# x loads shared by two issuing engines, adjacency issued amid them, and another order of values, packs and compares in a graph-attention kernel

## The diff under test

SyncE no longer issues all ten x loads: loads 3, 5, 7 and 9 are issued by ScalarE once load 0 has landed. GpSimd issues the adjacency loads from the third on when x load 6 has landed (before: load 8). The early signs on ScalarE and the negated scores on VectorE are placed elsewhere, the first values are scaled in another way, pack 1 goes ahead of the first product, product 2 ahead of compare 5. VectorE compares one map in units 4 to 9 (before: two in units 4, 5, 7 and 8); in the second pass it compares two maps in 12 units (before: 15). The casts of ScalarE stand one unit later, and the steps that end the first pass stand at every second unit.

```diff
@@ -57,6 +57,7 @@
     TURN_AT = 3
     XLOADS = [512, 512, 1024, 1024, 1024, 1024, 1024, 1024, 512, 512]
     X_AHEAD = 4
+    X_SCALAR = (3, 5, 7, 9)
     S_EARLY = 14
     S_BATCHES = {1: (0, 2), 13: (2, 14), 15: (14, 16)}
     DCOLS = ROW + HEADS
@@ -68,30 +69,32 @@
     PIECE = BANK
     NEGATED_EARLY = 2
     EARLY_COMPARES = ((3, 0, 0), (4, 0, 1), (5, 1, 0), (6, 1, 1), (7, 2, 0), (8, 2, 1), (10, 3, 0), (12, 3, 1))
-    EARLY_SIGNS = ((3, 0), (5, 0), (7, 1), (9, 1), (12, 2), (15, 2), (15, 3), (15, 3))
+    EARLY_SIGNS = ((3, 0), (5, 0), (7, 1), (9, 1), (11, 2), (13, 2), (15, 3), (15, 3))
     FIRST_PACK = 9
     EARLY_UNITS = 4
     LEAD = 2
     CLOSE_TO = 9
     ADJ_X = 3
-    ADJ_REST = 8
+    ADJ_REST = 6
     ADJ_FIRST = 2
     ADJ_HALF = UNITS // 2
     WEIGHTS_AT = 10
     SUMS_AT = 3
-    HIGH_AT = 1
+    HIGH_AT = 2
     EARLY_SIGNED = 4
     FIRST_ENDS = 7
     ENDS_AT = 4
-    KEEP_WARM = (14, 6, 22)
+    KEEP_WARM = (14, 6, 26)
     GROUPS = [(0, 2), (2, 2), (4, 2), (6, 1), (7, 1)]
 
     def vector_pairs(k):
         if k < EARLY_UNITS:
             return PAIRS[:2]
+        if k < 10:
+            return PAIRS[:1]
         if k < UNITS:
             return PAIRS[:2] if k % 3 else PAIRS[:1]
-        return PAIRS[:2] if k >= UNITS + 12 and k % 4 else PAIRS[:1]
+        return PAIRS[:2] if k >= UNITS + 14 and k % 3 else PAIRS[:1]
 
     def scalar_pairs(k):
         return [p for p in PAIRS if p not in vector_pairs(k)]
@@ -262,7 +265,8 @@
         def _(sp):
             sp.dma_start(att_in[:, :], att_cols).then_inc(att_loaded, 16)
             for i in range(len(XLOADS)):
-                sp.dma_start(x_all[:, starts[i]:starts[i + 1]], xT[:, starts[i]:starts[i + 1]]).then_inc(x_loaded[i], 16)
+                if i not in X_SCALAR:
+                    sp.dma_start(x_all[:, starts[i]:starts[i + 1]], xT[:, starts[i]:starts[i + 1]]).then_inc(x_loaded[i], 16)
             sp.wait_ge(drows_copied, 1)
             sp.dma_start(d_spread, d_rows[:, :]).then_inc(drows_stored, 16)
             sp.wait_ge(drows_stored, 16)
@@ -387,6 +391,10 @@
         @block.scalar
         def _(act):
             act.dma_start(w_in[:, :, :], weights).then_inc(w_loaded, 16)
+
+            act.wait_ge(x_loaded[0], 16)
+            for i in X_SCALAR:
+                act.dma_start(x_all[:, starts[i]:starts[i + 1]], xT[:, starts[i]:starts[i + 1]]).then_inc(x_loaded[i], 16)
 
             act.wait_ge(consts_ready, 1)
             nc.scalar.activation(warm[:, 1:2], ident[:, 0:1], ACT.Exp)
@@ -593,12 +601,11 @@
                     nc.vector.tensor_reduce(mx[:, HEADS:HEADS + 1], x_top[:, :], axis=AX.X, op=ALU.max)
 
             dve.wait_ge(s_copied, len(S_BATCHES))
-            negate_s(EARLY_UNITS * UT, TILES, 0)
-            negate_s(0, TILES, 1).then_inc(negated, 1)
             dve.wait_ge(mxT_ready, 1)
             dve.wait_ge(scale_ready, 1)
             link(nc.vector.tensor_reduce(mx_top[:, :], ps[0:MAXIMA, 0, 0:P], axis=AX.X, op=ALU.max))
             nc.vector.tensor_scalar(mx_diag[:, :], mx_scale[:, :], mx_top[:, :], None, ALU.mult).then_inc(diag_ready, 1)
+            negate_s(EARLY_UNITS * UT, TILES, 0).then_inc(negated, 1)
             dve.wait_ge(mxa_ready, 1)
 
             def shift(maxima, t0, t1, passes):
@@ -615,12 +622,11 @@
 
             dve.wait_ge(ones_set, 1)
             dve.wait_ge(exps_ready, 2)
+            link(nc.vector.tensor_scalar(e12[:, 0:QC, :], e12[:, 0:QC, :], hscale[:, :], None, ALU.mult))
             for u in range(FIRST_UNITS):
                 pairs = slice(u * QU, (u + 1) * QU)
-                for k in range(2):
-                    last = nc.vector.scalar_tensor_tensor(fbuf[:, 0, pairs, k, :], hq[:, pairs, :], hscale[:, :],
-                                                          e12[:, pairs, k].unsqueeze(2).to_broadcast([P, QU, VW]), ALU.mult, ALU.mult)
-                last.then_inc(first_f, 1)
+                nc.vector.tensor_tensor(fbuf[:, 0, pairs, :, :], hq[:, pairs, :].unsqueeze(2).to_broadcast([P, QU, 2, VW]),
+                                        e12[:, pairs, :].unsqueeze(3).to_broadcast([P, QU, 2, VW]), ALU.mult).then_inc(first_f, 1)
 
             def first_low_parts(u):
                 tiles = slice(u * UT, (u + 1) * UT)
@@ -658,6 +664,7 @@
                     dve.wait_ge(units_done, k - NMASK + 1)
                 if k == UNITS:
                     dve.wait_ge(dbc_loaded, 16)
+                    dve.wait_ge(negated, 3)
                 compare(k, vector_pairs(k)).then_inc(compared, 1)
 
             everything = slice(0, BLKS)
@@ -693,21 +700,22 @@
                     last = nc.vector.tensor_tensor(y[:, :, 0:HP * FO], y[:, :, 0:HP * FO], x_res[:, :, 0:HP * FO], ALU.add)
                 last.then_inc(first_end, 1)
 
+            pack_unit(1)
             dve.wait_ge(exps_ready, 4)
             nc.vector.tensor_scalar(e12[:, QC:SC, :], e12[:, QC:SC, :], hscale[:, :], None, ALU.mult).then_inc(exps_scaled, 1)
             dve.wait_ge(exps_scaled, 1)
             product(0)
-            dve.wait_ge(negated, 2)
-            pack_unit(1)
             low_parts(0)
             pack_unit(2)
             product(1)
             pack_unit(3)
+            dve.wait_ge(negated, 2)
             compare_unit(4)
             low_parts(1)
             pack_unit(4)
+            product(2)
             compare_unit(5)
-            product(2)
+            negate_s(0, TILES, 1).then_inc(negated, 1)
 
             for k in range(5, TOTAL):
                 if k <= CLOSE_TO:
@@ -724,8 +732,9 @@
                     if n + 1 < PASSES * VCHUNKS:
                         product(n + 1)
                 pack_unit(k)
-                if 0 <= k - UNITS - ENDS_AT < FIRST_ENDS:
-                    end_first_pass(k - UNITS - ENDS_AT)
+                at, odd = divmod(k - UNITS - ENDS_AT, 2)
+                if not odd and 0 <= at < FIRST_ENDS:
+                    end_first_pass(at)
 
             done = [0]
             done_of = [0] * len(GROUPS)
```

## The computation

```python
h_prime = (x @ weight.T).reshape(n, heads, f_out)
alpha_src = jnp.sum(h_prime * att_src, axis=-1)
alpha_dst = jnp.sum(h_prime * att_dst, axis=-1)
C = alpha_src[None, :, :] + alpha_dst[:, None, :]
adj_t = adj_matrix.T[..., None]
tau = adj_t * jnp.exp(jnp.maximum(0.2 * C, C))
tau_sum = jnp.sum(tau, axis=1, keepdims=True)
att_weights = tau / tau_sum
z = jnp.einsum('mnh,nhf->mhf', adj_t * att_weights, h_prime)
x = layernorm(x + z.reshape(n, heads * f_out) + bias)
```

## The kernel as it stood

| what | value |
|---|---|
| time, median of 3 runs | 247.14 us (246.17 to 247.45) |
| the profiled execution's own time | 246.69 us |
| its span, slowest of 8 cores | 244.9 us (238.7 to 244.9) |
| PE busy | 212.8 us (87%) |
| DVE busy | 214.1 us (87%) |
| ACT busy | 192.4 us (79%) |
| POOL busy | 30.1 us (12%) |
| mean granted TensorE clock of that core | 0.959 of full speed |

### One profiled run, no edit

The page is one execution under the profiler, slowest core; times in us unless marked ns, Lnnn a source line. Parts: engine busy times, 40 slices in busy tenths (PEclk is TensorE's granted clock), DMA queues, the critical chain, the costliest instruction groups (busy, mean ns, idle before and its releaser), DMA issues.

```text
span 244.9 us, 7318 instructions; the slowest of 8 cores (238.7 to 244.9 us)
## 1 busy us (share of the span) xinstructions
PE 212.8 (87%) x3288; PEld 206.2 (84%) x3288; DVE 214.1 (87%) x290; ACT 192.4 (79%) x218; POOL 30.1 (12%) x58
## 2 busy tenths in 40 slices
PE   1999859997599999889799998798999999979940
PEld 1678759997599999889799998798999999979930
DVE  2559969979999997988989799999999999993883
ACT  2389757399999999788699999999999999601330
POOL 2010997000000000000000060000000000000221
PEclk9999976999799999999999999999999999997995
DMA  5999999999999999999975120202020202000010
GB/s 120 262 273 124 76 69 78 79 84 86 84 178 116 78 84 86 85 88 83 88 67 117 29 47 1 47 3 48 0 47 3 47 3 44 3 3 1 24 45 22
DMA packets 9856, 17.27 MB, mean 71 GB/s; under 512 B 1088, under 2 KB 3424, under 8 KB 9696
## 3 DMA queue, kind: packets, MB, share of 16 engines
q0 software_dynamic: 5616, 10.28, 47.5%
q1 hardware_dynamic: 4064, 6.38, 9.7%
q10 hardware_dynamic: 144, 0.13, 0.2%
HBM read 39.52 MB, written 0.54 MB: 164 GB/s over the span
## 4 chain that ended last, share of the span: by engine, by line
DVE 54%; issue 14%; PE 4%; DMA 3%; another core or an unknown queue 2%; ACT 2%; POOL 1%; POOLq 0%; DVEq 0%
DVE mask L534 21%; DVE mask L552 18%; DVE fbuf L651 6%; DVE vals L643 5%; DMA vals<-fbuf 3%; PE ps L363 3%; PE ps L359 2%; ACT mask L397 1%; POOL rstd L895 1%; DVE hp L671 0%; ACT vals L441 0%; DVE stats L809 0%; DVE hp L680 0%; DVE hp L675 0%
## 5 line engine op out<-in xcount | busy, mean ns | idle before, releaser
L363 PE MATMUL ps<-vals,mask 128*128 128x132 f16 x2048 | 186.6, 223 | 0.0
L363 PEld LDWEIGHTS ps<-vals,mask 128*128 128x128 fp8e4 x2048 | 162.5, 98 | 0.0
L397 ACT ACTIVATE mask<-d_bc,s_all 128x1024 fp8e4<-128x1024 f32 x154 | 162.0, 1149 | 0.0
L359 PE MATMUL ps<-vals,adj_low 128*128 128x132 f16 x512 | 93.2, 225 | 7.3 <-DVE mask L552 7.3
L359 PE MATMUL ps<-vals,x_all 128*128 128x132 f16 x512 | 91.6, 223 | 5.3 <-DVE mask L552 5.2
L534 DVE TENSOR_SCALAR mask<-d_bc,neg_s 128x1024 fp8e4<-128x1024 f32 x102 | 73.3, 762 | 0.8 <-ACT hp L414 0.6
L359 PEld LDWEIGHTS ps<-vals,adj_low 128*128 128x128 fp8e4 x512 | 50.6, 99 | 8.3 <-DVE mask L552 4.4
L359 PEld LDWEIGHTS ps<-vals,x_all 128*128 128x128 fp8e4 x512 | 49.7, 97 | 6.9 <-DVE mask L552 5.1
L552 DVE SCALAR_TENSOR_TENSOR mask<-mask,x_all 128x2048 int32<-128x2048 int32 (+1 forms) x18 | 36.6, 2042 | 5.0 <-DMA x_all<-in_adj 5.0
L552 DVE SCALAR_TENSOR_TENSOR mask<-mask,adj_low 128x2048 int32<-128x2048 int32 (+1 forms) x20 | 37.1, 1855 | 1.2 <-ACT mask L397 1.2
L884 POOL DMA_DIRECT2D vals<-fbuf x7 | 3.7, 534 | 153.6 <-DVE fbuf L651 143.2
(11 more groups left out here) (89 smaller groups left out, 71.7 us busy)
## 6 DMA issues: line engine op xcount, KB each, us to landing
adj_low<-in_adj POOLq DMA_DIRECT2D x16, 256.0 KB, 22.3
x_all<-in_adj POOLq DMA_DIRECT2D x16, 256.0 KB, 68.6
x_all<-in_xT SPq DMA_DIRECT2D x6, 512.0 KB, 10.6
vals<-fbuf POOLq DMA_DIRECT2D x7, 264.0 KB, 2.9
x_all<-in_xT SPq DMA_DIRECT2D x4, 256.0 KB, 11.7
d_bc<-d_spread SPq DMA_DIRECT2D x1, 1024.0 KB, 12.1
x_res<-in_x_own SPq DMA_DIRECT2D x1, 512.0 KB, 7.5
out<-y SPq DMA_DIRECT2D x3, 128.0 KB, 1.8
```

Of the source, the lines that this page charges most:

```text
L359: nc.tensor.matmul(ps[:, b, HP * 2 * PW:SETS * 2 * PW].rearrange("p (l h v) -> p l h v", l=2, h=HP), adj_unit(u)[:, j, m], v.rearrange("p ...
L363: last = nc.tensor.matmul(ps[:, b, h * 2 * PW:(h + 1) * 2 * PW].rearrange("p (l w) -> p l w", l=2), mask_of(k, j, h)[:, m], v[:, :, h * PW ...
L397: return nc.scalar.activation(mask_of(k, j, h), d_bc[:, i * HP + h, :], ACT.Sign, bias=s_all[:, at:at + 1], saturate=False)
```

## Timing with the edit

Change in run time: -1.1%.

The changed kernel takes 244.01 us (median of 4 runs, 242.99 to 244.39) against 246.65 us for the kernel before beside it (4 runs, 245.90 to 247.45). The ratio is 0.9886, with a 95% interval from 0.9838 to 0.9934: about 2.6 us less. The profiled execution took 244.15 us, with a span of 242.4 us on its slowest core, number 6 (before: 244.9 us on core 4). Some executions of several of these kernels ran slower, most of them with two to four cores at a granted clock near 0.86, and the times and ratios here are those of the others.

What follows compares the result with a forecast made beforehand. It took the adjacency's DMA to bound the kernel until about 123 us and VectorE's last compares and packs the second pass. 2.1 + 0.6 = 2.7 us turned 247.1 into 244.4 us, 8 times in 10 between 240.8 and 247.9 us.

Steps and rivals of the forecast that it cites:

- the sum of 2.7 us: Whole kernel: 2.1 us from the second pass plus 0.6 us from the adjacency, so 247.1 becomes 244.4 us.
- Three compares fewer in the second pass: Second pass: the vector units lose three compares, two of them 1.40 us in the chain; 3 x 0.70 = 2.1 us.
- the rival that the forecast named: Second pass: last packs wait for ScalarE's three more signs, 3.4 us, adjacency gains nothing: 248.4 us; slower given 0.14.
- An earlier adjacency: First pass: earlier issue mostly reorders the same bytes; 0.6 us estimated, about half of VectorE's 1.06 us wait.
- A sooner start of the loop: Kernel start: GpSimd's earlier issue removes VectorE's 1.06 us wait for the fill, and TensorE starts sooner; little gain by itself.
- The first pass's gain is taken back by the adjacency: First pass, units 4 to 8: four compares to ScalarE free 3.0 us of VectorE; by 98 us the adjacency takes this back.

## Looking back

### Why the prediction came out right in time, and which of its steps did not

The main cause of the 2.6 us is the second pass's shares. That one line, changed alone in the kernel before, gave 241.81 us where the kernel before took 244.6 us beside it, a ratio of 0.9885 (0.9848 to 0.9923); the whole change gave 0.9886 (0.9838 to 0.9934). Everything else gave 0.9956 (0.9923 to 0.9989), and without the spreading of the steps that end the first pass 0.9969 (0.9934 to 1.0003). That the sum of 2.7 us came so near the measured 2.6 us is luck in part: of its two terms one fell short and the other brought nothing, and what filled the gap was not in it.

- **Three compares fewer in the second pass, forecast 2.1 us: right in mechanism, less in the mean core, more on the slowest.** VectorE runs almost without waits from the end of the first pass to the last pack, so what is taken from it there shortens the run. Over all eight cores VectorE's busy time in that stretch fell from 87.54 to 85.62 us, 1.9 us, but the stretch only from 88.14 to 86.80 us, 1.3 us. The other 0.6 us went into waits: in the profile after, VectorE waits 0.5 to 1.0 us at 165 to 171 us for ScalarE's signs on all eight cores, where before four cores had such a wait (0.2 to 1.0 us, at 154 to 158 us). That is the rival that the forecast named, that the signs given to ScalarE would make VectorE wait for it, at a smaller size and not at the end: after the change the chain that ended last runs through 31.2 us of ScalarE's signs on every core, from 139.60 to 170.90 us on the slowest, and then through VectorE again. Before, 18.7 us of them stood in it on five of the eight.
- **The term that made up for it was not in the forecast.** Before, TensorE waited three times for the last packs on every core (0.33, 0.61 and 0.61 us), and on two of the eight its granted clock then fell. On the slowest one it was 0.53 in the mean from 222 to 225 us, nearly all of it the lower of the two levels, 1.2 GHz, and 1.3 us more lay between the last pack and the tail. After the change TensorE waits once, 0.61 us, and the clock stays at 1.00 there. In the profiles of the three kernels with the new shares no core of 24 shows the long gap (all 2.75 us); in the three with the old ones and the whole adjacency, 7 of 24 do (4.0 to 4.4 us), and on all seven the clock fell within 0.8 us of the third wait. The waits are not all of it, since 17 cores had the same three and kept the clock; no run changes them alone. Since the time is that of the slowest core, a loss on some cores can weigh in full: on the slowest core before, the fall cost 1.3 us there and 0.3 us in the tail, of 2.4 us between the slowest cores of the two profiles. The Trainium skill, in "TensorE: Matmul & The Clock Gate", section "Part 1: The HAM clock gate (the "warmup" mystery)", says that the array is throttled by default and that activity releases it, between 2.4 and 1.2 GHz; the trace agrees, with a granted clock of 0.53 over 3 us after the waits, in which TensorE was busy throughout, and 1.00 again from 225 us.
- **An earlier adjacency, forecast 0.6 us: wrong.** Of the adjacency's loads the third and later ones were issued at 17.57 us instead of 24.33, but the first two, which wait for an x load that ScalarE now issues, at 17.57 instead of 11.63. The pack that waits for it last started at 124.08 us on the slowest core, 123.52 before, and the first pass's last pack ended at 130.90 us instead of 130.28 in the mean core. With the loads alone put back as before, the ratio was 0.9876 (0.9830 to 0.9922), no worse than the whole change. The forecast had said itself that the DMA engines are busy from 6 us on; half of a wait on VectorE was no measure for what they would save. The Trainium skill, in "DMA: Bandwidth & Descriptors", section "Issuing engines are not separate DMA queues", says that DMAs of different issuing engines end up on the same 16 DMA engines and interleave, so that issuing from several saves issue time only. The trace agrees in that the first pass's end stayed within 0.3 us whether the loads were shared or not. Issue time was not saved here either: all ten x loads had been issued by 7.88 us before, on core 4, and by 10.11 us after, on core 6.
- **A sooner start of the loop: wrong in sign.** It was expected that TensorE starts sooner since GpSimd is free sooner. VectorE's wait of 1.06 us for GpSimd's fill did go, but TensorE started at 35.52 us in the mean core, 34.82 before, and at 34.30 us with the loads alone put back as before. The x load that ScalarE issues first was late: VectorE waited 6.77 us for it, to 17.36 us, and ScalarE did its first work at 10.14 us, behind its four issues. TensorE did starve less around 60 us, as expected: from 52 to 67 us it idled 3.6 us in the mean core, 5.0 before.
- **The first pass's gain is taken back by the adjacency: right for the most part, and now shown.** The four compares moved in units 4 to 8 do put VectorE ahead, 2.56 us at 66 us on a core of the run with the new first pass alone; at 108 us it is level, having waited 2.67 us for a load instead of 1.90 us. In the mean core the waits for the adjacency grew from 3.79 to 6.38 us, 2.6 us, nearly the 3.0 us freed. Between two other kernels, run side by side on one chip, they grew from 3.00 us (the new shares alone, with the old first pass) to 4.87 us (the new first pass alone); the loop started 0.7 us later and the first pass ended 0.25 us sooner. With half of the adjacency left out, the lead of 3.1 us at 66 us was still there at 115 us, and the new first pass then gave 239.58 us against 240.88 with the old one, the latter a single run.

What stays open: what the rest of the change is worth on its own. Of its two intervals one leaves 0.1 to 0.8% and the other reaches nothing, and as the shares alone already give the whole change's ratio, the two parts do not plainly add up. Open too is what share of the gain is the clock. With the shares alone the mean core gained 1.8 us and the slowest core 2.6 us, so some 0.8 us came from the slowest cores alone, where a fall of the clock weighs most; no run separates it. Nor does one separate the number of compares from their place, one instead of two in the last unit.

### What to carry to other kernels

Work taken from an engine pays in the stage where that engine's end is the stage's end: three compares fewer in the second pass gave the whole change's ratio alone, four fewer in the first pass became for the most part waits for a load. Ask of each stage what it would wait for if the engine were free, and count transfers by their total on the DMA engines, not by when they are issued. With a time that is the slowest core's, look at every core's trace: before the change TensorE's clock fell at the end on two cores of eight, and one of them was the slowest.

### What the hardware showed beside that

On core 6 ScalarE's four issues of x loads took 5.22 us from 4.89 us on, 1.3 us each, while SyncE's six took 4.20 us from 1.24 us on, 0.7 us each. On the eight cores it was 3.04 to 5.22 us for the four and 3.05 to 4.63 us for the six. The load of ScalarE's activation table began at 1.24 us before. After, it stood behind the wait for x load 0, until 4.89 us, and behind the four issues, and began at 10.14 us, so that waits and issues placed ahead of an engine's first compute delayed all of it. Core 4 before, then core 6 after:

```profile
1.24 6.64 SPq L265 DMA_DIRECT2D x_all<-in_xT  x10
1.24 1.28 ACT L392 ACT_TABLE_LOAD   x1 [1.24 <-PEq L925]
```

```profile
1.24 4.20 SPq L269 DMA_DIRECT2D x_all<-in_xT  x6
...
4.89 5.22 ACTq L397 DMA_DIRECT2D x_all<-in_xT  x4
```
